# Queries of all heads made per quarter of the nodes in the setup of a two-layer graph kernel

## The edit

Three things change in the setup.

- SyncE issues the first quarter of x, then the query weights, then the other three quarters. Before, all four quarters of x came first.
- TensorE turns quarters 0 and 1, makes the eight query tiles of quarter 0 (four head pairs, two halves of 512 nodes), turns quarter 2, makes the tiles of quarter 1, turns quarter 3, and makes the tiles of quarters 2 and 3. The transposes use banks 0 to 3, the query tiles banks 4 to 7; before, both went round all eight. ScalarE follows in the same order, and VectorE reads the new banks.
- A slot of `stage` now holds all head pairs of one quarter, so a store to `q_planes` writes 512 rows of 1024 float16 numbers, where before it wrote 128 rows of 4096.

Keys and values are made as before.

```diff
         def _(sp):
-            for i in range(4):
+            def load_x(i):
                 sp.dma_start(x_all[:, i * T // 4:(i + 1) * T // 4, :], ...
+            load_x(0)
             for c in range(DC):
                 sp.dma_start(wq[:, c], ...).then_inc(wq_loaded, 16)
+            for i in range(1, 4):
+                load_x(i)
...
-                    sp.dma_start(q_planes[s, j * P:(j + 1) * P, :], stage[:, j % 2, s, :]
+                    sp.dma_start(q_planes[s, :, j * CHUNK:(j + 1) * CHUNK].rearrange("(j p) n -> p j n", p=P),
+                                 stage[:, j % 2, s, :].rearrange("p (j n) -> p j n", j=PAIRS)
                                  ).then_inc(pair_out[j % 2], 16)
...
         def _(pe):
+            def turn_x(i):
+                pe.wait_ge(x_loaded[i], 16)
+                for n in range(4):
+                    if i > 0:
+                        pe.wait_ge(xT_emptied, (i - 1) * 4 + n + 1)
+                    for b in range(BS):
+                        t = i * QT + (n % 2) * BS + b
+                        mm = pe.transpose(banks[:, n, b * P:(b + 1) * P],
+                                          x_all[:, t, (n // 2) * P:(n // 2 + 1) * P], ident[:, :])
+                    mm.then_inc(xT_filled, 1)
+
+            def project_x(w, n, j, m):
+                for c in range(DC):
+                    mm = pe.matmul(banks[:, n, :], w[:, c, 2 * j:2 * j + 2, :].rearrange("p h k -> p (h k)"),
+                                   xT_all[:, c, m * SUB:(m + 1) * SUB], start=(c == 0), stop=(c == DC - 1))
+                mm.then_inc(kv_filled, 1)
+
+            def queries(i):
+                pe.wait_ge(xT_emptied, 4 * i + 4)
+                for k in range(8):
+                    n = 8 * i + k
+                    if n >= 4:
+                        pe.wait_ge(kv_lo, n - 3)
+                    project_x(wq, 4 + n % 4, k // 2, 2 * i + k % 2)
+
+            turn_x(0)
+            turn_x(1)
             pe.wait_ge(wq_loaded, 16 * DC)
+            for i in range(4):
+                queries(i)
+                if i < 2:
+                    turn_x(i + 2)
+            pe.wait_ge(wkv_loaded, 16 * 2 * DC)
...
         def _(act):
+            empty_x(0)
+            empty_x(1)
             for p in range(2 * PAIRS):
+                high_planes(p)
+                if p < 2:
+                    empty_x(p + 2)
```

More of the change, by code:

```diff
@@ L486, in _ @@
             pe.wait_ge(const_ready, 1)
[L487 to L496, removed]
@@ L498, in _ @@
-            pe.wait_ge(xT_emptied, DC * T // BS)
-            pe.wait_ge(wq_loaded, 16 * DC)
[L500 to L514, removed]
+            QT = T // 4
@@ L515, in _ @@
+            turn_x(0)
+            turn_x(1)
+            pe.wait_ge(wq_loaded, 16 * DC)
+            for i in range(4):
[3 more added lines that the diff above has]
+            pe.wait_ge(wkv_loaded, 16 * 2 * DC)
+            n = PAIRS * NS
+            for j in range(PAIRS):
+                for m in range(NS):
+                    pe.wait_ge(kv_lo, n - 7)
+                    project_x(wk, n % 8, j, m)
+                    n += 1
             for t in range(T):
@@ L730, in _, with empty_x, high_planes @@
         def _(act):
[L732 to L737, removed]
-            for p in range(2 * PAIRS):
[L739 to L745, removed]
+            def empty_x(i):
+                for n in range(4):
+                    act.wait_ge(xT_filled, 4 * i + n + 1)
+                    first = i * CHUNK + (n % 2) * SUB
+                    act.activation(xT_all[:, n // 2, first:first + SUB], banks[:, n, :], ACT.Copy
+                                   ).then_inc(xT_emptied, 1)
+            def high_planes(p):
+                for k in range(NS):
+                    n = p * NS + k
+                    act.wait_ge(kv_filled, n + 1)
+                    if k == 0 and p >= 2:
+                        act.wait_ge(pair_out[p % 2], OUT_COUNT[p // 2])
+                    act.activation(stage[:, p % 2, 0, k * SUB:(k + 1) * SUB],
+                                   banks[:, 4 + n % 4 if p < PAIRS else n % 8, :], ACT.Copy,
+                                   scale=SCALE if p < PAIRS else 1.0).then_inc(kv_hi, 1)
+            empty_x(0)
+            empty_x(1)
+            for p in range(2 * PAIRS):
+                high_planes(p)
+                if p < 2:
+                    empty_x(p + 2)
+            n = 2 * PAIRS * NS
             for i in range(2):
@@ L912, in _ @@
                     if p < PAIRS:
-                        dve.scalar_tensor_tensor(out=lo, in0=banks[:, n % 8, :], scalar=SCALE, in1=hi,
+                        dve.scalar_tensor_tensor(out=lo, in0=banks[:, 4 + n % 4, :], scalar=SCALE, in1=hi,
                                                  op0=ALU.mult, op1=ALU.subtract).then_inc(kv_lo, 1)
```

## The computation

```python
q = jnp.einsum('nd,hdk->hnk', x, Wqs)     # x: 4096 x 256; 8 heads of 64
k = jnp.einsum('nd,hdk->hnk', x, Wks)
v = jnp.einsum('nd,hdk->hnk', x, Wvs)
scores = jnp.einsum('hqk,hmk->hqm', q, k) * kd ** (-0.5)
scores = scores + IDENTITY_BIAS * eye - MASK_VAL * (1.0 - max(adj, eye))
x = layernorm(x + einsum('hqm,hmk,hko->qo', softmax(scores), v, Wo))
h_neigh = (adj / (adj.sum(1) + 1e-5)) @ x
return layernorm(x + relu(h_neigh @ W_neigh.T + b_neigh + x @ W_self.T + b_self))
```

## Where the time went without the edit

| what | value |
| --- | --- |
| median of three executions | 2915.1 us (2913.53 to 2917.3) |
| the profiled execution's own time | 2916.43 us |
| its span in the trace | 2914.6 us |
| PE busy | 2853.4 us, 98% of the span |
| DVE, ACT, POOL busy | 79%, 78%, 51% |
| PE's share of the chain that ended last | 86% |

### One profiled run, no edit

How to read it: one execution, slowest core, us unless ns; L and a number is a source line. 1 busy time by engine, 2 the same in 40 slices (tenths; PEclk the granted TensorE clock), 3 DMA queues, 4 the chain that set the end, 5 groups by cost and what they waited for, 6 DMA issues and landing times.

```text
span 2914.6 us, 81852 instructions
## 1 busy us (share of the span) xinstructions
PE 2853.4 (98%) x27656; PEld 2097.4 (72%) x27656; DVE 2302.2 (79%) x4839; ACT 2285.7 (78%) x3970; POOL 1490.6 (51%) x904
## 2 busy tenths in 40 slices
PE   8999999999999999999999999999999999999999
PEld 4447777777777777777777777777777777745555
DVE  2368888888888888888888888888888888845555
ACT  3258888888888888888888888888888888845654
POOL 0016666666666666666666666666666666500000
PEclk9999999999999999999999999999999999999999
DMA  6628877777777777777777777777777777655674
GB/s 196 152 54 156 151 156 155 156 155 155 153 151 151 151 153 152 151 153 153 155 155 155 156 156 156 157 152 151 150 147 150 151 153 154 123 185 190 262 262 153
DMA packets 1206276, 460.88 MB, mean 158 GB/s; under 512 B 1161936, under 2 KB 1183696, under 8 KB 1200080
## 3 DMA queue, kind: packets, MB, share of 16 engines
q1 hardware_dynamic: 1206224, 460.23, 72.0%
HBM read 166.46 MB, written 16.78 MB: 63 GB/s over the span
## 4 chain that ended last, share of the span: by engine, by line
PE 86%; SPq 4%; DMA 3%; DVE 2%; issue 2%; POOL 2%; ACT 1%; DVEq 0%; POOLq 0%; ACTq 0%
PE banks L534 26%; PE banks L565 14%; PE banks L574 13%; PE banks L554 13%; PE banks L701 8%; PE banks L509 4%; PE banks L591 2%; PE banks L690 2%; PE banks L669 2%; SPq L318 2%; DMA flank<-in_adj_dram 2%; PE banks L518 1%; SPq L314 1%; DVE addmask L940 1%; POOL prob L454 1%
## 5 line engine op out<-in xcount | busy, mean ns | idle before, releaser
L955 DVE CUSTOM_DVE_ANT_0 prob<-banks,addmask 128x1024 f32<-128x1024 f32 x1024 | 1245.5, 1219 | 256.7 <-PE banks L534 166.6
L758 ACT ACTIVATE prob<-prob,neg_max 128x1024 f32<-128x1024 f32 x1024 | 1168.4, 1153 | 25.1 <-DVE neg_max L962 24.6
L454 POOL TENSOR_TENSOR prob<-prob,flank 128x1024 f16<-128x1024 f32 x512 | 1095.6, 2140 | 128.5 <-ACT flank L765 88.3
L448 POOL CAST flank<-prob 128x1024 f16<-128x1024 f32 x256 | 265.3, 1036 | 868.5 <-ACT prob L758 865.3
L967 DVE TENSOR_TENSOR probT<-banks,probT 128x512 f16<-128x512 f32 x1024 | 676.0, 681 | 31.5 <-ACT probT L770 31.5
L534 PE MATMUL banks<-kstack,q_hi 128*128 128x512 f16 x2048 | 609.4, 379 | 30.2 <-DVE chunk_max L955 28.3
L534 PE MATMUL banks<-kstack,q_lo 128*128 128x512 f16 x2048 | 609.1, 379 | 0.0
L565 PEld LDWEIGHTS banks<-vstack,probT 128*128 128x128 f16 x8192 | 510.7, 98 | 127.4 <-issue 10.3
L565 PE MATMUL banks<-vstack,probT 128*128 128x128 f16 x8192 | 583.8, 219 | 3.2 <-DVE probT L967 2.7
L770 ACT ACTIVATE probT<-banks 128x512 f16<-128x512 f32 x1024 | 555.1, 597 | 33.5 <-PE banks L554 1.0
L574 PE MATMUL banks<-vstack,crossT 128*128 128x128 f16 x8192 | 541.8, 219 | 4.0 <-DMA crossT<-prob 4.0
(11 more groups left out here) (80 smaller groups left out, 1594.8 us busy)
## 6 DMA issues: line engine op xcount, KB each, us to landing
flank<-in_adj_dram SPq DMA_DIRECT2D x128, 512.0 KB, 4.3
addmask<-in_adj_dram SPq DMA_DIRECT2D x16, 2048.0 KB, 7.6
flank<-in_adj_dram SPq DMA_DIRECT2D x16, 2048.0 KB, 9.6
q_planes<-vstack SPq DMA_DIRECT2D x8, 1024.0 KB, 5.9
q_hi<-q_planes SPq DMA_DIRECT2D x128, 64.0 KB, 2.4
q_lo<-q_planes SPq DMA_DIRECT2D x128, 64.0 KB, 2.3
kstack<-vstack SPq DMA_DIRECT2D x16, 512.0 KB, 8.1
crossT<-flank SPq DMA_TRANSPOSE x512, 3.3
```

Of the source, the lines that this page charges most:

```text
L448: pool.tensor_copy(high_plane[:, 1, :], prob[:, h % 2, 3 * CHUNK:N]).then_inc(plane_high_ready[1], 1)
L454: pool.tensor_tensor(low_plane(h, i), prob[:, h % 2, first:first + CHUNK], high_plane[:, i, :], ALU.subtract).then_inc(plane_low_ready[i], 1)
L758: act.activation(cols, cols, ACT.Exp, bias=neg_max[:, h % 2:h % 2 + 1], accum_out=chunk_sum[:, h % 2, c:c + 1]).then_inc(exp_ready, 1)
L955: dve.tensor_tensor_reduce(prob[:, h % 2, cols], score_ps[c % 2].rearrange("p b n -> p (b n)"), addmask[:, cols], 1.0, LOWEST, ALU.add, AL ...
```

## On the chip

Change in run time: -0.18%.

The changed kernel takes 2909.12 us (median, 2907.62 to 2914.44) against 2915.1 us; the ratio is 0.9982 with a 95% interval of 0.9974 to 0.9989, so 3 to 8 us less. The range of the forecast (2911.3 us, 2907.5 to 2915.3 us) holds the time.

The account below looks back on a forecast made before the run. The prediction took PE to bound the setup: queries starting at 15.4 us, plus 55.0, 3.4 and 0.9 us, end at 74.7 against 78.7 us, some 4 us earlier. It forecast 2911.3 us, range 2907.5 to 2915.3 us.

Parts of the forecast that it names:

- What the gain is made of: Setup: the gain is PE's idle time before 15.65 us that queries can fill, and everything behind shifts by it; some 4 us.
- The forecast's own sum: End of the queries in the setup: 15.4 + 55.0 + 3.4 + 0.9 = 74.7 us against 78.7 us before.
- The landing of quarter 1 and the start of the queries: Setup: weights take about 2.4 us, quarter 1 lands near 12.0 us, its 16 transposes end near 15.4 us, queries start.
- The later 32 transposes: Setup, left to do after the queries start: 32 transposes at the later pace of 0.105 us, 3.4 us.
- The slow start of the queries: First queries on PE: if they start at the slow pace as before, that costs some 0.9 us, an estimate.
- The gain behind the queries: Keys' and values' stages: they keep their order, so the setup's gain should reach the end nearly whole.
- The way to a slower end: Query stores in 2 KB pieces take far longer than 5.9 us, holding ScalarE; about 2920 us; slower by over 0.2%: 0.03.

## Afterwards

### Why the prediction was right in size and wrong in its reason

**What the gain is made of: wrong.** The prediction put the whole gain on PE's idle time before the last quarter of x lands (15.65 us), which queries would fill. The main cause is another part of the same change: both column halves of a quarter of x are turned when the quarter lands. Before, the transposes went through the left halves of all quarters first, so 40 of 64 stood behind the last quarter, some 24 of them at the slow pace, and the queries started 7.83 us after that quarter had landed. With the order of the transposes alone changed, and no query moved, the queries start 2.81 us after it, the first scores come at 186.04 us in place of 191.07, and the kernel takes 2909.74 us (ratio 0.9978, 0.9969 to 0.9987), as much as the full change with its 185.72 us and 2909.12 us. The prediction had the 40 transposes in its rows and counted them as work that has to stand somewhere; it did not ask why they stood behind the last quarter.

Nor is idle time the whole of what was saved. Of the 4.77 us by which the keys start earlier in the changed kernel, PE's waits are 2.45 us; the 64 transposes took 10.76 us in place of 12.81, as 32 of them and not some 16 ran at the later pace, which is 2.05 us; the queries took 0.27 us less. The forecast's own sum held such a part, since it priced 32 transposes at the later pace, but its reason did not name it. With the order alone changed the split was 2.04 us of waits and 2.85 us of pace.

**What the interleaving and the early weights are worth.** With the interleaving alone undone, the first scores come at 186.68 us: 0.96 us of 5.35 us is its own. The early weights are what this interleaving needs, and they have a price: with all quarters turned first, the last quarter of x lands at 17.97 us behind them, and at 15.78 us where the weights come behind x. So up to the keys the changed kernel has no lead: they start at 73.75 us, and at 73.63 us with the order of the transposes alone changed. With the weights behind x and queries still interleaved, PE waited 5.82 us for them and started at a granted clock of 0.50, the first scores came at 190.23 us, and the time was that of before (ratio 1.0004, 0.9995 to 1.0014). So the parts do not add up; the cheapest edit alone has nearly all.

**The landing of quarter 1 and the start of the queries: right.** The prediction put the landing of quarter 1, behind the query weights, at 12.0 us and the end of its transposes, where the queries start, at 15.4 us; measured were 11.87 and 15.48 us, an early landing and slower transposes that in part offset each other. The later 32 transposes were put at 3.4 us and took 1.75 us twice. The sum came near the result because the changed kernel's own timeline was laid out rightly from these, whatever made it shorter than before.

**The slow start of the queries: mis-sized.** The prediction's sum added 0.9 us for queries that start at the slow pace. That term was nothing: the first eight tiles took 13.73 us, the pace of the rest. It was taken from the kernel before, where PE kept the slow pace for 5.2 us of unbroken work after three short bursts with gaps; in the changed kernel it had turned 32 blocks with one gap of 1.58 us and was fast when the queries began. The same term was real in the changed kernel with the weights loaded behind x, where PE had waited 5.82 us for them: there the first eight tiles took 15.42 us. The Trainium skill, "TensorE: Matmul & The Clock Gate", Part 1, says that the throttled clock is the default and that activity releases it. That run agrees on the release, with 0.50 granted after the idle stretch and 0.98 in the window from 21.0 us. The default it does not show, since the column read 1.00 at the program's start.

**The gain behind the queries: missed by some 0.6 us.** The prediction let the keys' and values' stages keep their time. From the start of the keys to the first scores the kernel took 112.55 us before and 111.97 us after. Kernels with queries staged a pair of heads at a time took 112.4 to 112.6 us, those staged a quarter of the nodes at a time 111.9 to 112.1 us. The difference lies in one wait of PE in the values, 0.70 and 0.84 us in the first kind and 0.19 to 0.38 us in the second; the rest takes 111.7 us in all six. By the chain this wait goes back to the last store of the keys. The lines of before and after, first that store, then PE's wait:

```profile
137.55 9.20 DMA kstack<-vstack
148.19 41.47 PE L518 MATMUL banks<-wreg,prob 128*128 128x512 f32 x96 [0.84 <-DVE vstack L920]
...
132.77 8.62 DMA kstack<-vstack
142.84 41.47 PE L538 MATMUL banks<-wreg,prob 128*128 128x512 f32 x96 [0.25 <-DVE vstack L950]
```

Why that store ends sooner was not isolated. With it and the missing 0.9 us the setup gained 5.35 us where about 4 was forecast. Behind the first scores nothing changed that these traces could show: 2723.5 us before, 2723.6 us after, where the six kernels spread from 2718.8 to 2724.2 us.

**The way to a slower end: did not come.** The prediction's strongest way to a longer time was that the stores of the queries, in smaller pieces, take far longer and hold ScalarE. In pieces of 2 KB they landed in 5.8 us against 5.9 us, and PE made the query tiles without a gap.

### What to carry to other kernels

When input arrives in pieces, count what is still undone when the last piece lands, and put nothing there that an earlier piece already allowed: here the order of two loops held 24 transposes too many behind the last load, and putting it right was worth 5 us of 2915 without any rescheduling of the stage that follows. When a change bundles several reorderings, try the smallest alone. And an in-order engine that is given a later stage's work early needs that work's inputs early too, or it waits with ready work behind the wait.

### What the runs showed of the hardware

- The granted clock in the records does not show the slow pace at the program's start: in the change the first 32 transposes took 0.23 us each and the later ones 0.11 us, with 1.00 granted in both, while in the change with the weights loaded behind x, where PE idled 5.82 us, the column fell to 0.50. So it is not shown that the early slow pace is the lower clock. The Trainium skill, "TensorE: Matmul & The Clock Gate", Part 1, warns that clock events in a trace have been seen to be unreliable. Here the pace of equal instructions told more.
- Transposes were slow even right behind work. With 18 transposes of the identity put ahead of the changed kernel's first quarter, these took 4.10 us; after a wait of 1.10 us the next 16 still took 3.67 us, and the 16 after a further 1.55 us of waiting took 1.97 us. Without the 18, the 16 of quarter 1 took 3.61 us, while x arrived at the same rate (354 against 348 to 359 GB/s).
